# Routing and the last experts of a two-layer graph transformer in one block: tokens ordered by one-hot products on TensorE, rows gathered instead of scattered

## The chip, the cores and the metric

The kernel runs on one core of one Trainium2 chip. Time is device time of that core in microseconds (us); less is better. The engines are TensorE (PE, with its weight loads as PEld), VectorE (DVE), ScalarE (ACT), GpSimd (POOL) and SyncE (SP, which here only issues DMAs). They run independently and wait for one another by semaphores.

## The reference

A graph of 6250 nodes with 256 features goes through two layers. Each adds to x a graph convolution or attention, a linear-attention mixer, and then a feed-forward part in which each node is sent to one of 8 experts. The change concerns only the last feed-forward part, on `h = layernorm(x)`:

```python
H = jax.nn.gelu(xf @ W1 + b1, approximate=False)          # 256 -> 1024, the same for all experts
probs = jax.nn.softmax((H @ Wg + bg) / TEMP, axis=-1)     # 8 experts
assign = jnp.argmax(probs, axis=-1)
for e in range(Wd.shape[0]):
    y = H @ Wd[e] + bd[e]                                 # 1024 -> 256, the expert's own
    sel = (assign == e)[:, None]
    out = out + jnp.where(sel, probs[:, e:e + 1] * y, 0.0)
```

No expert has a limit on its tokens. All is float32.

## The kernel before

The kernel is a row of stages. Each is a block in which every engine has its own program; the next block starts when all engines have finished and the DMAs that the block waits for have landed. The 6250 rows are padded to 6272, 49 blocks (`NB`) of 128. The chip's memory holds blocks of rows, one row to a partition. The last stages are these:

- `stage_tail` (L2917): seven groups of seven blocks. It finishes the attention, normalises each row into `xn`, stores x to `out` (L2974), turns the rows on PE, computes H for all rows and from it the logits of the 8 experts. Its last PE work is 49 small products of 8 columns (L3120), its last instruction the bias add on DVE (L3069).
- `stage_route` (L1436) with `capacity=None`: a chain of dependent DVE instructions on 128 x 392 (49 blocks by 8 experts). It finds each row's expert, its probability, and with two products on PE (with a triangle `before` and with `ones`) the row's place within its expert. Experts are padded to whole blocks of 128 slots, 56 blocks at most. L1539 to L1546 count, in 7 pairs of instructions, which expert owns each block (`block_expert`). L1562 writes the slot number of each row. The token number and the probability are put beside the row's 256 features, in columns 256 and 257.
- `stage_dispatch` (L1577): POOL issues 49 indirect DMAs (L1586), each scattering 128 rows of 258 numbers to their slots in the DRAM tensor `slots1`. Slots that no row fills must read as zero, so the prologue (L803) has stored zeros to `slots1`.
- `stage_experts1` (L3150): SP loads W1 and b1 (L3180), POOL the 8 expert matrices, 8 MB in all, and their biases (L3194, L3196). PE and DVE wait for all of them before their first instruction (`dloaded`). Then come 8 groups of 7 blocks. A group is loaded from `slots1` by one DMA (L3186), turned on PE (`turn`, L3221, 14 transposes), multiplied by W1 (`first`, L3231, 64 instructions), put through Gelu on ACT (L3269), multiplied by the expert's matrix (`second`, L3246, 112 instructions, the expert chosen by a register), biased on DVE (L3312), scaled by the probability on ACT (L3273) and added to `out` by an indirect DMA of POOL for each block (L3201). PE's order is `first(n)`, `turn(n + 1)`, `second(n)`. PE and ACT run most groups in a hardware loop (`staggered`, `in_pairs`).

A product of two float32 matrices counts as two PE instructions in the trace, a transpose as one.

Of the kernel before, what the change touches and what calls it, by code (L numbers as in the profile page):

```python
# [1435 lines left out]
def stage_route(nc, k, name, logits, rows, to_slot, capacity=None, block_expert=None):  # L1436

    SLOTS = EXPERTS * NB
    with ExitStack() as ctx:
        sb, ps, sem = allocators(nc, ctx, name)
        prob = sb("prob", [P, NB])
        token = sb("token", [P, NB], i32)
        best = sb("best", [P, NB])
        hot = sb("hot", [P, NB, EXPERTS])  # L1450
        exps = sb("exps", [P, NB, EXPERTS])
        code = sb("code", [P, EXPERTS])
        codes = sb("codes", [P, NB, EXPERTS])
        first = sb("first", [P, NB])
        tot = sb("tot", [P, NB, EXPERTS])
        run = sb("run", [P, NB, EXPERTS])
        zero = sb("zero", [P, NB])
        pos = sb("pos", [P, NB])
        slot = sb("slot", [P, NB])
        kept = sb("kept", [P, NB])  # L1460
        away = sb("away", [P, NB])
        size = sb("size", [P, EXPERTS])
        size_i = sb("size_i", [P, EXPERTS], i32)
        ends = sb("ends", [P, EXPERTS])
        below = sb("below", [P, P])
        owner = sb("owner", [P, P])
        p_in = ps("p_in", [P, 512])
        p_tot = ps("p_tot", [P, 512])
        v, exped, counted, numbered = sem("v"), sem("exped"), sem("counted"), sem("numbered")
        flat = lambda t: t[:, :, :].rearrange("p b e -> p (b e)")  # L1470
        wide = lambda t: t[:, :].unsqueeze(2).to_broadcast([P, NB, EXPERTS])
        with nc.Block() as block:
            @block.gpsimd
            def _(pool):
                nc.gpsimd.iota(token[:, :], pattern=[[P, NB]], base=1, channel_multiplier=1).then_inc(numbered, 1)

            @block.tensor
            def _(pe):
                pe.wait_ge(v, 8)
                nc.tensor.matmul(p_in[:, 0:SLOTS], k.before[:, :], flat(hot), start=True, stop=True)  # L1480
                nc.tensor.matmul(p_tot[:, 0:SLOTS], k.ones[:, :], flat(hot), start=True, stop=True).then_inc(counted, 1)

            @block.scalar
            def _(act):
                act.wait_ge(v, 3)
                nc.scalar.activation(flat(exps), flat(exps), ACT.Exp).then_inc(exped, 1)

            @block.vector
            def _(dve):
                nc.vector.tensor_reduce(best[:, :], logits[:, :, :], AX.X, ALU.max).then_inc(v, 1)  # L1490
                nc.vector.tensor_scalar(code[:, :], k.iota[:, 0:EXPERTS], -float(EXPERTS), None, ALU.add).then_inc(v, 1)
                dve.wait_ge(v, 2)
                nc.vector.tensor_tensor(exps[:, :, :], logits[:, :, :], wide(best), ALU.subtract).then_inc(v, 1)
                nc.vector.tensor_tensor(hot[:, :, :], logits[:, :, :], wide(best), ALU.is_equal).then_inc(v, 1)
                dve.wait_ge(v, 4)

                nc.vector.tensor_tensor(codes[:, :, :], hot[:, :, :], code[:, :].unsqueeze(1).to_broadcast([P, NB, EXPERTS]),
                                        ALU.mult).then_inc(v, 1)
# [1651 lines left out]
def stage_experts1(nc, k, rows, w1, b1, wd, bd, block_expert, out):  # L3150

    groups = SLOT_GROUPS
    with ExitStack() as ctx:
# [23 lines left out]
        with nc.Block() as block:  # L3177
            @block.sync
            def _(sp):
# [7 lines left out]
                for n in range(groups):  # L3187
                    load(n, n % 2)
# [268 lines left out]
```

## Time and profile before

| | |
|---|---|
| median of 3 runs | 6631.54 us (6629.08 to 6635.96) |
| the profiled execution's own time | 6630.43 us |
| its span, first to last instruction | 6628.7 us |
| busy: PE, DVE, POOL, ACT | 67%, 59%, 55%, 34% |
| `stage_tail` | 5763 to 6054 us |
| `stage_route` | 6054 to 6073 us |
| `stage_dispatch` | 6074 to 6143 us |
| `stage_experts1` | 6143 to 6628.7 us |

Times in rows are us from the start of the span. A row of the timeline reads: start, duration, engine, line, operation, output<-inputs, shapes, number of merged instructions; in brackets how long the engine was idle ahead of it, and what ended that. A clock of 1.00 is 2.4 GHz for TensorE, 0.50 is 1.2 GHz.

### The profile page before, as it was taken

What the parts mean: (1) busy time and instruction counts of PE and PEld (TensorE: products, weight loads), DVE (VectorE), ACT (ScalarE), POOL (GpSimd) and SP (SyncE); (2) the same over time, 40 slices, a digit from 0 to 9 for tenths busy, and PEclk for the clock granted to TensorE, in tenths of its full rate; (3) what the DMA queues carried; (4) which work ended last, traced back from release to release, by engine and by line L of the source; (5) the groups of instructions that cost most, each with busy time, mean ns of one, the idle gap of its engine ahead of it and who ended that gap; (6) DMA issues with size and microseconds to landing.
All of it is one profiled execution on the core that took longest, in us unless ns stands there. A gap on an engine that the chain in (4) does not pass through costs nothing. (4 is left out here: it accounts for less than half of the span.)

```text
span 6628.7 us, 83384 instructions
## 1 busy us (share of the span) xinstructions
PE 4454.5 (67%) x16290; PEld 2992.8 (45%) x16291; DVE 3929.2 (59%) x13256; ACT 2274.1 (34%) x7945; POOL 3618.4 (55%) x3644
## 2 busy tenths in 40 slices
PE   2477777655555676995467777774466666595699
PEld 2354555444444465663234444443344444342466
DVE  9655566455555564334477777776677888762010
ACT  1233333100000022221177777774344455341122
POOL 0477777367777722121667777735777777402211
PEclk5688888877778797997777777776677777797899
DMA  4333333233333332334644444424444444411321
GB/s 176 109 110 111 109 111 110 75 101 103 103 104 103 104 102 74 76 79 107 185 120 115 117 114 117 115 65 83 129 126 129 129 129 130 130 56 41 101 37 19
DMA packets 405092, 688.98 MB, mean 104 GB/s; under 512 B 88152, under 2 KB 285124, under 8 KB 403249
## 3 DMA queue, kind: packets, MB, share of 16 engines
q0 software_dynamic: 183536, 466.73, 26.7%
q1 hardware_dynamic: 207136, 212.10, 10.3%
q10 hardware_dynamic: 14112, 6.90, 0.5%
q8 instruction: 90, 1.47, 0.1%
q14 instruction: 218, 1.78, 0.1%
HBM read 557.40 MB, written 116.41 MB: 102 GB/s over the span
## 5 line engine op out<-in xcount | busy, mean ns | idle before, releaser
L2200 POOL DMA_INDIRECT gat_rows<-table,src_idx x1664 | 1651.9, 993 | 603.2 <-issue 443.0
L157 POOL DMA_INDIRECT conv_rows<-table,tile_src x1568 | 1504.7, 960 | 816.2 <-issue 467.5
L2263 PE MATMUL gat_bank<-gat_rows,gat_hot 128*128 128x264 f32 (+1 forms) x3328 | 1312.6, 533 | 551.9 <-DVE acc L2132 376.3
L191 PE MATMUL conv_part<-conv_rows,conv_hot 128*128 x3328 | 1093.5, 497 | 696.0 <-POOLq L150 610.3
L191 PEld LDWEIGHTS conv_part<-conv_rows,conv_hot 128*128 128x128 f32 x3328 | 822.3, 256 | 976.0 <-issue 818.5
L228 DVE TENSOR_TENSOR acc<-acc,conv_part 128x256 f32 x1664 | 701.5, 422 | 848.3 <-PE conv_part L191 724.3
L2307 ACT ACTIVATE gat_rows<-gat_rows 128x64 f32<-128x64 f32 (+1 forms) x4160 | 1164.1, 365 | 0.1
L2263 PEld LDWEIGHTS gat_bank<-gat_rows,gat_hot 128*128 128x128 f32 x3328 | 754.1, 254 | 894.0 <-DVE acc L2132 575.0
L2132 DVE TENSOR_TENSOR acc<-acc,gat_bank 128x264 f32 (+1 forms) x1664 | 703.1, 423 | 372.3 <-PE gat_bank L2263 215.1
L215 DVE TENSOR_SCALAR conv_hot<-iota,lane,weight 128x128 f32<-128x128 f32 x1664 | 448.1, 358 | 5.7 <-PEq L91 5.7
L1413 ACT ACTIVATE mid_xt<-mid_pt 128x512 f32<-128x512 f32 x49 | 29.1, 596 | 1090.7 <-PE mid_pt L1250 1090.7
L483 ACT ACTIVATE mix_sq<-mix_kv 128x64 f32<-128x64 f32 x800 | 165.1, 272 | 536.4 <-PE mix_kv L446 536.4
L2109 DVE TENSOR_SCALAR gat_hot<-iota,lane 128x128 f32<-128x128 f32 x1664 | 346.2, 288 | 0.3 <-DVE acc L2041 0.2
L1654 POOL DMA_INDIRECT x<-experts_y,experts_ids x64 | 100.4, 1569 | 394.2 <-DVE experts_y L1769 384.4
L3201 POOL DMA_INDIRECT out<-experts_y,experts_ids x56 | 86.4, 1543 | 383.1 <-ACT experts_y L3273 383.1
L2274 ACT ACTIVATE gat_kept_share<-gat_grown 1x4 f32<-1x4 f32 (+1 forms) x102 | 20.7, 203 | 643.3 <-DVE gat_grown L2088 643.3
L1690 PE MATMUL experts_py<-experts_w,xn 128*128 128x256 f32 x1024 | 222.3, 379 | 0.0
L1680 PE MATMUL experts_ph<-experts_xt,experts_w 128*128 128x512 f32 x512 | 221.7, 593 | 0.0
L3246 PE MATMUL experts_py<-experts_wd,experts_ht 128*128 x896 | 207.6, 396 | 10.1 <-issue 10.1
L1690 PEld LDWEIGHTS experts_py<-experts_w,xn 128*128 128x128 f32 x1024 | 194.0, 190 | 26.5 <-issue 0.5
L3246 PEld LDWEIGHTS experts_py<-experts_wd,experts_ht 128*128 128x128 f32 x896 | 178.3, 200 | 38.3 <-issue 12.1
L3231 PE MATMUL experts_ph<-experts_xt,experts_w 128*128 128x448 f32 x512 | 194.5, 541 | 0.0
(552 smaller groups left out, 5896.3 us busy)
## 6 DMA issues: line engine op xcount, KB each, us to landing
gat_rows<-table,src_idx POOLq DMA_INDIRECT x1664
conv_rows<-table,tile_src POOLq DMA_INDIRECT x1568, 2.8
experts_w<-in_L_ffn_w SPq DMA_DIRECT2D x16, 1024.0 KB, 11.0
table<-acc SPq DMA_DIRECT2D x14, 896.0 KB
gat_rec<-record SPq DMA_DIRECT2D x52, 160.2 KB
experts_x<-slots SPq DMA_DIRECT2D x8, 1032.0 KB, 6.2
slots<-prep_zeros SPq DMA_DIRECT2D x8, 1024.0 KB
experts_wd<-in_L_ffn_Wd POOLq DMA_DIRECT2D x8, 1024.0 KB
```

What stands on the lines that cost most here:

```text
L157: nc.gpsimd.indirect_dma_start(out=rows[:, t % RINGT, :], out_offset=None, in_=table, in_offset=bass.IndirectOffsetOnAxis(ap=k.tile_src[:, ...
L191: nc.tensor.matmul(part[j % BANKS][:, 0:D], hot[:, h, j, :], rows[:, bass.ds(slots[j], 1), :].rearrange("p a d -> p (a d)"), start=True, s ...
L215: last = nc.vector.tensor_scalar(hot[:, h, j, :], k.iota[:, :], k.lane[:, bass.ds(s + j, 1)], weights[:, bass.ds(s + j, 1)], ALU.is_equal, ...
L228: nc.vector.tensor_tensor(a, a, part[j % BANKS][:, 0:D].unsqueeze(1), ALU.add).then_inc(added, 1)
L1680: last = nc.tensor.matmul(ph[f % 4][:, 0:HW], w1_sb[:, h, c, f * P:(f + 1) * P], xt[:, c, half * HW:(half + 1) * HW], start=(c == 0), stop ...
L1690: last = nc.tensor.matmul(py[t % 2][:, 0:D], ht[:, f, t * P:(t + 1) * P], w2_sb[:, h, f, :], start=(f == 0), stop=(f == FC - 1))
L2109: last = nc.vector.tensor_scalar(hot[:, n % 2, j, :], k.iota[:, :], k.lane[:, G * n + j:G * n + j + 1], None, ALU.is_equal)
L2132: nc.vector.tensor_tensor(to, to, bank[j % BANKS][:, 0:ROW].unsqueeze(1), ALU.add).then_inc(added, 1)
L2200: nc.gpsimd.indirect_dma_start(out=rows[:, s % SLOTS, :], out_offset=None, in_=table, in_offset=bass.IndirectOffsetOnAxis(ap=k.src_idx[:, ...
L2263: nc.tensor.matmul(bank[s % BANKS][:, 0:ROW], hot[:, s // G % 2, s % G, :], rows[:, s % SLOTS, :], start=True, stop=True).then_inc(multipl ...
L2307: nc.scalar.activation(row[:, h, 0:W - 2], row[:, h, 0:W - 2], ACT.Copy, scale=row[:, h, W - 2:W - 1]).then_inc(scaled, 1)
L3246: last = nc.tensor.matmul(py[(t + h) % 2][:, 0:D], ht[:, f, t * P:(t + 1) * P], wd_sb[:, bass.ds(experts[t], 1), f * D:(f + 1) * D].rearra ...
```

## The change

Routing, dispatch and experts become one block, `stage_experts1`; `stage_route` and `stage_dispatch` are gone.

- The tail stores `xn` to the DRAM tensor `xn_rows`, one DMA of 896 KB for each of its 7 groups, on SP.
- `slots1` is gone, and with it its 8 clearing stores of 903 KB in the prologue.
- The new block starts with the loads of W1, the biases and the 8 expert matrices, all on SP.
- The routing arithmetic stands in that block. From a row's slot number it makes two one-hots: which of 128 rows of a block (`row_hot`, 49 x 128 x 128), and which of 56 blocks (`values`, 49 x 56), the latter once times the token number (DVE) and once times the probability (ACT, 49 copies). PE sums over the 49 blocks the products `row_hot[b]` by `values[b]`, 112 columns each. The sum holds, for each slot, the token that goes there and its probability; an empty slot holds zero.
- POOL then gathers each group's 7 blocks of rows from `xn_rows` by token number (7 indirect DMAs for a group; an empty slot takes row 0, and its result goes to rows behind the output). Gathers of group n + 2 stand on POOL behind the scatters of group n.
- The count of each block's owner stands on DVE behind all that. Only `second(0)` on PE and the first bias adds on DVE wait for the expert matrices.
- The loops of PE and ACT over the groups are written out.

```diff
@@ stage_tail, SP
                     sp.wait_ge(summed, (g + 1) * CG)
                     sp.dma_start(in_blocks(out)[:, b, :], acc[:, b, 0:D]).then_inc(stored, 16)
-                sp.wait_ge(stored, 16 * NG)
+                    sp.wait_ge(normed, (g + 1) * CG)
+                    sp.dma_start(in_blocks(xn_out)[:, b, :], xn[:, b, :]).then_inc(stored, 16)
+                sp.wait_ge(stored, 16 * 2 * NG)
@@ stage_experts1, SP
-                def load(n, h):
-                    sp.wait_ge(turned, GB * n + GB)
-                    sp.wait_ge(named, n + 1)
-                    sp.dma_start(x_sb[:, h, :, :], rows[:, bass.ds(GB * n, GB), :]).then_inc(loaded[h], 16)
-                for n in range(groups):
-                    load(n, n % 2)
+                sp.dma_start(bd_sb[:, :, :], bd.rearrange("e (a n) -> a e n", a=1).to_broadcast([P, EXPERTS, D])).then_inc(dloaded, 16)
+                for e in range(EXPERTS):
+                    sp.dma_start(wd_sb[:, e, :].rearrange("p (f n) -> p f n", n=D),
+                                 wd[e].rearrange("(f p) n -> p f n", p=P)).then_inc(dloaded, 16)
@@ stage_experts1, POOL
+                def gather(n, h):
+                    pool.wait_ge(turned, GB * n + GB)
+                    for t in range(GB):
+                        j = GB * n + t
+                        nc.gpsimd.indirect_dma_start(
+                            out=x_sb[:, h, t, :], out_offset=None, in_=xn,
+                            in_offset=bass.IndirectOffsetOnAxis(ap=from_i[:, j:j + 1], axis=0)).then_inc(gathered[h], 16)
...
+                pool.wait_ge(placed, 1)
+                gather(0, 0)
+                gather(1, 1)
                 for n in range(groups):
                     send(n, n % 2)
+                    if n + 2 < groups:
+                        gather(n + 2, n % 2)
@@ stage_experts1, PE
+                pe.wait_ge(chosen, 1)
+                nc.tensor.matmul(py[0][:, 0:SLOTS], k.before[:, :], flat(hot), start=True, stop=True)
+                nc.tensor.matmul(py[1][:, 0:SLOTS], k.ones[:, :], flat(hot), start=True, stop=True).then_inc(counted, 1)
+                pe.wait_ge(weighted, NB)
+                for b in range(NB):
+                    pe.wait_ge(rows_hot, b // CG + 1)
+                    last = nc.tensor.matmul(pt[:, 0, 0:2 * BLOCKS], row_hot[:, b, :], values[:, b, :, :].rearrange("p a q -> p (a q)"),
+                                            start=(b == 0), stop=(b == NB - 1))
+                last.then_inc(summed, 1)
+                pe.wait_ge(valued, 2)
                 pe.sem_inc(turned, 2 * GB)
                 pe.wait_ge(wloaded, 32)
-                pe.wait_ge(dloaded, 16 * (1 + EXPERTS))
...
                 def second(n, h):
+                    if n == 0:
+                        pe.wait_ge(dloaded, 16 * (1 + EXPERTS))
+                        pe.wait_ge(owned, 1)
@@ stage_experts1, ACT
+                act.wait_ge(blocks_hot, 2)
+                for b in range(NB):
+                    nc.scalar.activation(values[:, b, 1, :], values[:, b, 1, :], ACT.Copy, scale=prob[:, b:b + 1]).then_inc(weighted, 1)
@@ stage_experts1, DVE, behind the row's slot number pos_i
+                nc.vector.tensor_tensor(values[:, :, 1, :], k.iota[:, 0:BLOCKS].unsqueeze(1).to_broadcast([P, NB, BLOCKS]),
+                                        at_block[:, :].unsqueeze(2).to_broadcast([P, NB, BLOCKS]), ALU.is_equal).then_inc(blocks_hot, 1)
+                dve.wait_ge(blocks_hot, 1)
+                nc.vector.tensor_tensor(values[:, :, 0, :], values[:, :, 1, :],
+                                        token[:, :].unsqueeze(2).to_broadcast([P, NB, BLOCKS]), ALU.mult).then_inc(blocks_hot, 1)
+                for g in range(NG):
+                    b = slice(g * CG, (g + 1) * CG)
+                    nc.vector.tensor_tensor(row_hot[:, b, :], k.iota[:, :].unsqueeze(1).to_broadcast([P, CG, P]),
+                                            at_row[:, b].unsqueeze(2).to_broadcast([P, CG, P]), ALU.is_equal).then_inc(rows_hot, 1)
+                dve.wait_ge(summed, 1)
+                then(nc.vector.tensor_copy(raw[:, :], pt[:, 0, 0:BLOCKS]))
+                nc.vector.tensor_copy(probs[:, :], pt[:, 0, BLOCKS:2 * BLOCKS]).then_inc(valued, 1)
+                settle()
+                nc.vector.tensor_scalar(from_i[:, :], raw[:, :], -1.0, 0.0, ALU.add, ALU.max).then_inc(placed, 1)
```

On TensorE, between the end of the tail (`tail_pt`, the products of 8 columns) and the first group of the experts, before:

```order
L3120 MATMUL tail_pt<-tail_pick,tail_raw_logits 128x8 x49
L2954 UNCONDITIONAL_BRANCH
L1477 UNCONDITIONAL_BRANCH
L1480 MATMUL route1_p_in<-route1_hot,before 128x392
L1481 MATMUL route1_p_tot<-route1_hot,ones 128x392
L1472 UNCONDITIONAL_BRANCH
L3210 UNCONDITIONAL_BRANCH
L3221 MATMUL experts1_pt<-ident,experts1_x 128x128 x14
```

And now; `experts1_ht` holds the row one-hots at first and `experts1_xy` the block one-hots, later the rows x and the results y:

```order
L2965 MATMUL tail_pt<-tail_pick,tail_raw_logits 128x8 x49
L2797 UNCONDITIONAL_BRANCH
L3084 UNCONDITIONAL_BRANCH
L3087 MATMUL experts1_py0<-experts1_hot,before 128x392
L3088 MATMUL experts1_py1<-experts1_hot,ones 128x392
L3092 MATMUL experts1_pt<-experts1_xy,experts1_ht 128x112 x49
L3104 MATMUL experts1_pt<-ident,experts1_xy 128x128 x14
```

Two changes of block (a pair of branches each) have become one, and the 49 products of 112 columns stand ahead of the first transposes.

On GpSimd, from the dispatch to the end, before:

```order
L1586 DMA slots<-xn,to_slot 7168x258 x49
L1582 UNCONDITIONAL_BRANCH
L90 ISA
L3190 UNCONDITIONAL_BRANCH
L3192 IOTA experts_dump_i 128x56
L3194 DMA experts_bd<-in_L_ffn_bd 128x2048
L3196 DMA experts_wd<-in_L_ffn_Wd 128x8x256 x8
L3201 DMA out<-experts_y,experts_ids 13440x256 x56
```

And now, up to the scatters of the third group:

```order
L3055 IOTA experts_token_i 128x49
L3056 IOTA experts_dump_i 128x56
L3062 DMA experts_xy<-xn_rows,experts_from_i 128x256 x14
L3070 DMA out<-experts_xy,experts_ids 13440x256 x7
L3062 DMA experts_xy<-xn_rows,experts_from_i 128x256 x7
L3070 DMA out<-experts_xy,experts_ids 13440x256 x7
L3062 DMA experts_xy<-xn_rows,experts_from_i 128x256 x7
L3070 DMA out<-experts_xy,experts_ids 13440x256 x7
```

The 49 scatters and the weight loads have left POOL; 56 gathers stand between its scatters into `out`.

## Rows read from the trace of the kernel before

**Rows 1.** Busy time by stage: us, then each engine, granted clock, DMA share, GB/s.

```profile
6054.00:6074.00 20.00, 2.98 (x4) 1.18 (x4) 15.12 (x51) 1.81 (x2) 0.17 (x1) 0.50 0.00 0
6074.00:6143.00 69.00, 0.00 (x0) 0.00 (x0) 0.00 (x0) 0.00 (x0) 47.89 (x49) 0.50 0.26 94
6143.00:6180.00 37.00, 0.00 (x0) 0.00 (x0) 0.19 (x1) 1.28 (x1) 7.85 (x10) 0.50 0.98 334
6180.00:6618.00 438.00, 421.38 (x1520) 288.75 (x1520) 47.27 (x135) 112.90 (x186) 84.88 (x55) 0.96 0.19 29
```

**Rows 2.** The chain of waits, 6143 to 6240: start, duration, what.

```profile
6150.57 29.94 DMA experts_wd<-in_L_ffn_Wd
...
6180.60 0.68 PE experts_pt L3221 x2
```

**Rows 3.** Timeline, all engines, around the routing: start, us, engine, line, operation.

```profile
6035.49 17.40 PE L3120 MATMUL tail_pt<-tail_pick,tail_raw_logits 128*128 128x8 f32 x98 [0.75 <-DVE tail_raw_logits L3055]
...
6054.45 0.56 DVE L1490 TENSOR_REDUCE route_best<-logits 128x49 f32<-128x392 f32 x1 [0.96 <-PEq L91]
...
6061.10 0.57 DVE L1516 COPY route_tot<-route_p_tot 128x392 f32<-128x392 f32 x1 [1.81 <-PE route_p_tot L1481]
...
6072.46 0.19 DVE L1562 CAST to_slot<-route_pos 128x49 int32<-128x49 f32 x1
```

**Rows 4.** Timeline, SyncE queue, start of the expert stage.

```profile
6143.29 0.38 SPq L3180 DMA_DIRECT2D experts_w<-in_L_ffn_W  x1
```

**Rows 5.** Instruction groups of the last part: count, busy us, mean ns, idle.

```profile
L1544 DVE TENSOR_TENSOR route_owner<-route_owner,route_below 128x128 f32<-128x128 f32 x7 | 2.0, 292 | 0.2
```

**Rows 6.** Timeline, VectorE: tensor products of 392 and of 896 elements.

```profile
20.98 1.08 DVE L939 TENSOR_TENSOR prep_step_blk<-prep_iota_sf,prep_step_tile 128x896 f32<-128x896 f32 x1
...
6071.26 0.57 DVE L1557 TENSOR_TENSOR route_run<-route_run,route_hot 128x392 f32<-128x392 f32 x1
```

**Rows 7.** Timeline, ScalarE, first attention stage: scaled copies of 64 elements.

```profile
3401.12 5.83 ACT L2307 ACTIVATE gat_rows<-gat_rows 128x64 f32<-128x64 f32 x24
```

**Rows 8.** Timeline, TensorE: 128-column work at low and full clock.

```profile
46.82 0.47 PE L1070 MATMUL prep_psB<-ident,prep_got_dstf 128*128 128x128 f32 x1 [18.33 <-DVE prep_got_dstf L963]
...
51.14 0.42 PE L1072 MATMUL prep_psA<-ident,prep_got_srcf 128*128 128x128 f32 x1
...
452.97 1.05 PE L439 MATMUL mix_dots<-mix_kc,mix_vs 128*128 128x128 f32 x8
```

**Rows 9.** Busy time by stretch, first 12 us of the expert stage.

```profile
6180.00:6186.00 6.00, 5.02 (x16) 3.11 (x17) 3.15 (x10) 0.00 (x0) 0.00 (x0) 0.50 0.00 0
6186.00:6192.00 6.00, 6.00 (x17) 2.94 (x16) 0.00 (x0) 2.13 (x4) 0.00 (x0) 0.97 0.53 157
```

**Rows 10.** Timeline, GpSimd gather beside VectorE, second attention stage.

```profile
5718.44 0.95 POOL L2200 DMA_INDIRECT gat_rows<-table,src_idx  x1 [0.30 <-issue]
...
5718.82 0.62 DVE L2109 TENSOR_SCALAR gat_hot<-iota,lane 128x128 f32<-128x128 f32 x2
```

**Rows 11.** Line 157, convolution gathers: from issue to landing.

```profile
DMA to landing us min/median/max: 2.7/2.8/4.6
```

**Rows 12.** The chain of waits, TensorE in the expert groups.

```profile
6239.89 24.05 PE experts_ph L3231 x64
...
6593.95 24.19 PE experts_py L3246 x112
```

**Rows 13.** Instruction groups of the last part: second products, all eight groups.

```profile
L3246 PE MATMUL experts_py<-experts_wd,experts_ht 128*128 x896 | 207.6, 396 | 10.1 <-issue 10.1
```

**Rows 14.** Timeline, GpSimd, last scatter of the first group.

```profile
6241.28 1.54 POOL L3201 DMA_INDIRECT out<-experts_y,experts_ids  x1 [1.91 <-ACT experts_y L3273]
```

**Rows 15.** Timeline, VectorE, last normalisation of the tail.

```profile
5997.34 2.35 DVE L3039 TENSOR_SCALAR xn<-acc,tail_mean,tail_rn 128x256 f32<-128x256 f32 x7
```

**Rows 16.** Timeline, prologue: clearing stores, then the first use of the gather.

```profile
15.95 26.66 SPq L871 DMA_DIRECT2D slots<-prep_zeros  x24
...
44.72 1.06 DVE L962 CAST prep_got_srcf<-prep_got 128x896 f32<-128x896 int32 x1
```

More of the change, by code:

```diff
@@ L3147, in _, with stage_experts1 @@
                     activate(n, 1, range(FC - 2, FC))
-def stage_experts1(nc, k, rows, w1, b1, wd, bd, block_expert, out):
+def stage_experts1(nc, k, logits, xn, w1, b1, wd, bd, block_expert, out):
     groups = SLOT_GROUPS
+    BLOCKS = groups * GB
+    SLOTS = EXPERTS * NB
     with ExitStack() as ctx:
@@ new lines, in _ @@
+                then(nc.vector.memset(zero[:, :], 0.0))
+                dve.wait_ge(exped, 1)
+                then(nc.vector.tensor_reduce(prob[:, :], exps[:, :, :], AX.X, ALU.add))
+                settle()
+                then(nc.vector.reciprocal(prob[:, :], prob[:, :]))
+                dve.wait_ge(numbered, 2)
+                then(nc.vector.tensor_copy(token[:, :], token_i[:, :]))
+                then(nc.vector.tensor_copy(dump[:, :], dump_i[:, :]))
+                dve.wait_ge(counted, 1)
@@ new lines, in _ @@
+                then(nc.vector.tensor_copy(flat(tot), py[1][:, 0:SLOTS]))
+                settle()
+                for e in range(EXPERTS):
+                    then(nc.vector.tensor_tensor_scan(run[:, :, e], tot[:, :, e], zero[:, :], 0.0, ALU.add, ALU.add))
+                settle()
+                then(nc.vector.tensor_tensor(flat(tot), py[0][:, 0:SLOTS], flat(tot), ALU.subtract))
+                then(nc.vector.tensor_scalar(size[:, :], run[:, NB - 1, :], float(P - 1), None, ALU.add))
+                settle()
@@ new lines, in _ @@
+                then(nc.vector.tensor_copy(size_i[:, :], size[:, :]))
+                then(nc.vector.tensor_tensor(run[:, :, :], run[:, :, :], tot[:, :, :], ALU.add))
+                settle()
+                then(nc.vector.tensor_single_scalar(size_i[:, :], size_i[:, :], 7, op=ALU.arith_shift_right))
+                settle()
+                then(nc.vector.tensor_copy(size[:, :], size_i[:, :]))
+                settle()
+                then(nc.vector.tensor_tensor_scan(ends[:, :], size[:, :], zero[:, 0:EXPERTS], 0.0, ALU.add, ALU.add))
@@ new lines, in _ @@
+                settle()
+                then(nc.vector.tensor_tensor(starts[:, :], ends[:, :], size[:, :], ALU.subtract))
+                settle()
+                then(nc.vector.tensor_scalar(starts[:, :], starts[:, :], float(P), None, ALU.mult))
+                settle()
+                then(nc.vector.tensor_tensor(run[:, :, :], run[:, :, :], each(starts), ALU.add))
+                settle()
+                then(nc.vector.tensor_tensor(run[:, :, :], run[:, :, :], hot[:, :, :], ALU.mult))
@@ new lines, in _ @@
+                then(nc.vector.memset(owner[:, :], 0.0))
+                for e in range(EXPERTS - 1):
+                    settle()
+                    then(nc.vector.tensor_scalar(below[:, :], k.iota[:, :], ends[:, e:e + 1], None, ALU.is_ge))
+                    settle()
+                    then(nc.vector.tensor_tensor(owner[:, :], owner[:, :], below[:, :], ALU.add))
+                settle()
+                nc.vector.tensor_copy(block_expert[:, :], owner[0:1, 0:P // 2]).then_inc(owned, 1)
```

263 lines of the change are left out of this document (80 added, 183 removed).

## The prediction

> **What bounds the kernel now.** I read first the stages' busy times, to see where every engine stands still. Between the tail and the last experts nobody works much [rows 1]: in the 20 us of the routing DVE alone is busy, in the 69 us of the dispatch only POOL (49 instructions, 47.9 us), in the next 37 us only the DMA engines (share 0.98, 334 GB/s). From 6180 on PE is busy 421 of 438 us. So the end of the kernel is PE's work behind 6180.6, and what sets that start is worth its full length. Then I read the chain of waits: PE's first transpose at 6180.60 is released by the DMA of the expert matrices, 29.94 us of pure transfer behind their last issue [rows 2]. Those loads couldn't start sooner, since they are in a block that opens when the scatters have landed. The timeline gives the marks of the routing [rows 3]: last products of the tail from 6035.49 for 17.40 us, first routing instruction at 6054.45, the counts back from PE at 6061.10, the slot numbers ready at 6072.46 + 0.19 = 6072.65. The expert stage opens at 6143.29 [rows 4]. So 126 us pass between 6054.45 and 6180.60 with PE all but idle, in series: route 18, dispatch 71, weights 37.
>
> **The change part by part.** I date each step of the new block from 6054.45, since the tail ahead of it keeps its PE work.
>
> Weights. W1, the biases and the matrices (10 MB) are now issued by SP at 6054.5. Before, 10 MB and two loads of x (12 MB) took 37 us [rows 1, 4]; 10 MB at 334 GB/s is 31 us, so all is there at about 6087. They are needed by second(0), some 28 us behind PE's first transpose. They come off the path; the 37 us end at nothing else but the routing.
>
> Routing. Up to 6061.10 the chain is the same. Then 6072.65 - 6061.10 = 11.55 us remain, of which the 7 pairs that count the owners take 7 x (2 x 0.29 + 0.07) = 4.6 us [rows 5] and move behind the gather's indices; with their memset 4.8. That leaves 6.8 us, to 6067.9; a cast, a shift, an and, and two casts in place of one cast, each about 0.19 like L1562 [rows 3] and partly overlapped, make it 6068.5.
>
> Block one-hots. Two DVE operations of 49 x 56 = 2744 elements. The same form costs 0.57 us at 392 and 1.08 at 896 elements [rows 6]: 1.01 ns an element, so 1.08 + 1848 x 0.00101 = 2.95 us each (3.3 if scaled straight). Both: 6.0, to 6074.5. The 7 row one-hots of 896 elements (7.6 us, to 6082) run beside ACT and are hidden by it.
>
> Probability copies. 49 on ACT, 56 elements each. 24 back-to-back scaled copies of 64 elements took 5.83 us, 0.243 each [rows 7]: 11.9 us, to 6086.6 with the last one's drain. PE waits for all 49, so they are on the path in full.
> The Trainium skill, "ScalarE: Activation LUTs", Rules for kernel authors, budgets about 0.3 us per ACTIVATE plus 0.83 ns an element. By that rule the copies would be 49 x 0.346 = 17.0 us and the end 5 us later; the trace's 0.243 disagrees, and I go by the trace.
>
> Products. 49 float32 products of 112 columns are 98 instructions. At clock 0.50, 128 columns went at (51.14 - 46.82)/20 = 0.216 us from start to start, 21 transposes; at full clock 8 instructions took 1.05 us, 0.131 each with the last one's drain [rows 8]. For 112 columns that is 0.189 and 0.115. PE has stood still by then, and the clock was 0.50 in the idle stretches [rows 1] and for the first 6 us of the expert stage, then 0.97 [rows 9]. I take 6 us at the low clock (32 instructions) and 66 x 0.115 = 7.6: 13.6 us, to 6100.2. Bounds: all at full clock 11.3, all at 0.50 18.5 (as in the 8-column products, which stayed low).
>
> Indices. Three DVE operations of 56 elements at 0.2, then two more and the semaphores to PE and POOL: 1.5 us, to 6101.7.
>
> Gather. POOL issues a gather every 0.95 + 0.30 = 1.25 us [rows 10]; the seventh starts at 6101.7 + 7.5 = 6109.2. From issue to landing such a gather takes 2.7 to 4.6 us, median 2.8 [rows 11]; I take 3.3: 6112.5. Gather(1) follows on POOL until 6121, long before turn(1). The owner count on DVE (4.8 us) ends near 6107, hidden under the gather; without that cover it would be in full on the path.
> The Trainium skill, "SBUF — State Buffer", Who interferes with whom, says that a DVE tensor_scalar may hold a port that GpSimd needs to write the descriptors of its DMAs, and that it then blocks fully. Seven of the owner operations are of that kind, so by the rule gather(0) would end up to 2 us later. In the trace a gather is issued in 0.95 us with such an operation running beside it [rows 10], so I add nothing.
>
> PE then starts at 6112.5 instead of 6180.6: 68.1 us earlier.
>
> Steady state. A group is first (24.05 us), turn with its gaps, second (24.19 in the last group) [rows 12]; the eight seconds sum to 207.6 us [rows 13], 26.0 on average, so 14 us in all go to a lower clock after the gaps, and may vary. Nothing on PE changes but that the groups are written out; the last groups were so already, and went at 24.19, no slower than looped ones. The rows of a group came by one DMA before; now gather(n + 2) waits on POOL behind the scatters of group n. The last scatter of group 0 starts at 6241.28 [rows 14], 1.4 us after second(0) ended at 6239.89, and lasts 1.54; seven gathers later, at +2.9 + 0.3 + 7.5 = +10.7, the last is issued, at +13.5 to +15.3 it has landed. turn(n + 2) comes after first(n + 1), 24.05 us behind the same mark. The cover is 9 us; so nothing.
>
> Tail and prologue. The 7 stores of xn (6.4 MB in 290 us) stand on SP ahead of the own-row load of the group after next, which waits for DVE's later work anyway. The last is issued when the last normalisation ends at 5997.34 + 2.35 = 5999.7 [rows 15] and lands long before 6053; zero. In the prologue 7.4 MB of clearing stores go (8 of 24 DMAs) [rows 16], but DVE, the busy engine there, reaches the gathered edges at 44.72 without a wait, so what could land earlier gains at most a few us; I take zero.
>
> **Sum.** 6628.7 - 68.1 = 6560.6 us of span; the profiled execution's own time is 1.7 us above its span (6630.43), so 6562.3. The median of the runs is 1.1 us above that execution: 6563.
>
> The bounds of this sum: towards faster, products at full clock 2.3, landing at 2.7 us 0.6, dips of the clock 14, prologue perhaps 3; towards slower, products all at the low clock 4.9, one-hots 0.7, landing 1.3, deeper dips of the same size 14. They do not all fall together; 6550 to 6580 covers what is likely of them.
>
> **Rivals.**
> (a) Late gathers. What is behind second(n) on POOL takes longer than 24 us, and PE waits in turn(n + 2) for six groups. For it: an eighth of the 7168 slots is empty and reads row 0, so many reads of one row, which the rows of before don't show; and the scatters add their rows on the way to memory in the same queue. Against it: the gathers of before keep a pace of 1.25 us [rows 10], and nothing is lost until that is 2.9. If gathers went at the 3.45 us from one scatter to the next [rows 14], the last would be issued at +3.2 + 6 x 3.45 = +23.9 and land at +27.2, 3.2 us late in each of six groups: 19 us, and 6 x (3.45 - 1.25) = 13 more in gather(0). That leaves 36 of the 68 us: 6595.
> (b) The same mechanism on the other side. It turns the change slower when six waits and the first gather eat 68 us: with p from one gather to the next, 6 x (3.2 + 6p + 3.3 - 24) + 6 x (p - 1.25) = 68, so p = 4.3 us. At 5 us it costs 98, so 6661. Nothing in the rows is near that for a gather.
> (c) PE's clock profits. With a gap of 12 us instead of 120 ahead of the groups, and other phases of the gaps, the 14 us of dips and the low-clock start go: 6548.
> (d) The change doesn't do what it says: PE still stands until the matrices are there. That they are asked for 89 us earlier speaks against it; if their transfer ran at half speed beside the routing, they would land at 6117, still before second(0). It costs nothing until 2.7 times as slow.
>
> **Chances.** Forecast 0.83 (own range 6552 to 6576), (a) 0.06, (b) 0.02, (c) 0.08, (d) 0.01. Less than 0.2% (13 us) cannot be told from no change in this kernel. Faster by more: 0.96; within it: 0.015; slower: 0.025. The range is 6550 to 6580: it takes in part of (c) and leaves (a) out.
>
> **What would show it.** In the profile of the changed kernel: the matrices landed by about 6090; the last ACT copy near 6086 and the first product right behind it; 98 instructions in 11 to 18 us; first gather near 6102, PE's first transpose near 6112; no wait of a transpose for a gather behind the first; 437 us from the first transpose to PE's end as before. Wrong would be a first transpose behind 6120, or TensorE waiting for gathers in every group, or groups that are longer though PE waits for nothing.

## The result, and the profile after

| | before | after |
|---|---|---|
| median | 6630.31 us (6625.49 to 6635.96, 4 runs) | 6551.35 us (6550.68 to 6552.70, 4 runs) |
| profiled execution: own time, span | 6630.43, 6628.7 us | 6550.68, 6549.0 us |
| tail begins (its bias load on SP) | 5762.48 | 5750.92 |
| first routing instruction | 6054.45 | 6042.89 |
| PE's first transpose of the experts | 6180.60 | 6100.03 |
| from there to the end | 448.1 us | 449.0 us |

The ratio is 0.9884 (95% interval 0.9872 to 0.9896): 79 us faster, 11 more than the 68 of the forecast. The median lies 11.6 us below the forecast 6563, 1.4 inside the range of 6550 to 6580 and just outside the forecast's own 6552 to 6576. The table already says where the extra time is. From the first routing instruction to the end the kernel took 574.25 us and now takes 506.11: 68.1 us less, the sum of the forecast. The other 11.6 us of the two profiles are there before the first changed instruction of the tail runs.

The timeline of the changed kernel around the routing, which answers [rows 3]:

```profile
6042.89 0.56 DVE L3179 TENSOR_REDUCE experts_best<-logits 128x49 f32<-128x392 f32 x1 [0.87 <-PEq L91]
...
6049.48 0.57 DVE L3199 COPY experts_tot<-experts_py 128x392 f32<-128x392 f32 x1 [1.96 <-PE experts_py L3088]
...
6056.47 3.02 DVE L3234 TENSOR_TENSOR experts_xy<-iota,experts_at_block 128x2744 f32<-128x2744 f32 x1
6059.52 3.02 DVE L3237 TENSOR_TENSOR experts_xy<-experts_xy,experts_token 128x2744 f32<-128x2744 f32 x1
6062.45 7.09 DVE L3241 TENSOR_TENSOR experts_ht<-iota,experts_at_row 128x896 f32<-128x896 f32 x7
6062.57 11.48 ACT L3153 ACTIVATE experts_xy<-experts_xy,experts_prob 128x56 f32<-128x56 f32 x49 [17.88 <-DVE experts_xy L3237]
6074.10 13.64 PE L3092 MATMUL experts_pt<-experts_xy,experts_ht 128*128 128x112 f32 x98 [24.66 <-ACT experts_xy L3153]
6087.78 0.21 DVE L3244 COPY experts_raw<-experts_pt 128x56 f32<-128x56 f32 x1 [18.23 <-PE experts_pt L3092]
...
6089.46 1.03 POOL L3062 DMA_INDIRECT experts_xy<-xn_rows,experts_from_i  x1 [46.29 <-PEq L3096]
...
6090.08 0.45 DVE L3255 TENSOR_SCALAR experts_below<-iota,experts_ends 128x128 f32<-128x128 f32 x1
...
6097.07 0.94 POOL L3062 DMA_INDIRECT experts_xy<-xn_rows,experts_from_i  x1 [0.30 <-issue]
...
6100.03 1.09 PE L3104 MATMUL experts_pt<-ident,experts_xy 128*128 128x128 f32 x4 [12.29 <-DMA experts_xy<-xn_rows,experts_from_i]
```

The reader sees a chain in which one engine hands over to the next: DVE's one-hots, ACT's 49 copies, PE's 98 products, DVE's indices, POOL's gathers, the landing. Each bracket names the one before it.

The same stretch by stage, in the columns of [rows 1]:

```profile
6042.89:6062.89 20.00, 2.98 (x4) 1.18 (x4) 17.32 (x41) 2.09 (x4) 0.28 (x2) 0.50 1.00 336
6062.89:6073.00 10.11, 0.00 (x0) 0.00 (x0) 6.66 (x7) 10.11 (x45) 0.00 (x0) 0.50 1.09 348
6073.00:6078.00 5.00, 3.90 (x18) 3.90 (x19) 0.00 (x0) 1.05 (x5) 0.00 (x0) 0.50 0.18 54
6078.00:6083.00 5.00, 5.00 (x41) 5.00 (x41) 0.00 (x0) 0.00 (x0) 0.00 (x0) 0.87 0.00 0
6083.00:6088.00 5.00, 4.74 (x43) 4.56 (x41) 0.22 (x2) 0.00 (x0) 0.00 (x0) 1.00 0.00 0
```

The DMA share is 1.00 and more for the first 30 us and then falls: the 10 MB of weights land near 6074, beside the routing, where before they had 37 us to themselves. PE's products begin at a granted clock of 0.50 and end at 1.00.

Behind the first transpose, the instruction groups and the waits (who waited <- for what: us in total, times, longest), with [rows 13, 14] as their counterparts:

```profile
L3132 PE MATMUL experts_py<-experts_wd,experts_ht 128*128 x896 | 206.5, 395 | 9.6 <-issue 9.6
PE experts_pt L3104 <- DMA experts_xy<-xn_rows,experts_from_i: 12.3, 1, 12.3
```

```profile
6161.28 1.55 POOL L3070 DMA_INDIRECT out<-experts_xy,experts_ids  x1 [1.91 <-ACT experts_xy L3165]
6163.13 1.01 POOL L3062 DMA_INDIRECT experts_xy<-xn_rows,experts_from_i  x1 [0.30 <-issue]
...
6170.73 0.95 POOL L3062 DMA_INDIRECT experts_xy<-xn_rows,experts_from_i  x1 [0.30 <-issue]
```

PE waits for a gather once, ahead of the first group. The last of the seven gathers behind group 0's scatters starts at 6170.73 and, with a landing of 2.9 us, is there near 6173.6. The turn that reads them starts in the chain of waits at

```profile
6159.89 24.05 PE experts_ph L3114 x64
6183.95 0.23 PE experts_pt L3104 x2
```

so 10 us of cover are left, 9 in the forecast.

### The profile page after: what moved, and what is told of

Read it like the earlier page. It is cut to its first block and busy times, and to the rows that moved or that the text cites. A ratio compares the mean times of both kernels' runs of the same rounds, so it can differ in the third digit from the quotient of the medians.

```text
span 6549.0 us, 83147 instructions
## 1 busy us (share of the span) xinstructions
PE 4479.6 (68%) x16388; PEld 3012.2 (46%) x16389; DVE 3943.3 (60%) x13248; ACT 2282.8 (35%) x7991; POOL 3610.3 (55%) x3642
## 5 line engine op out<-in xcount | busy, mean ns | idle before, releaser
L3070 POOL DMA_INDIRECT out<-experts_xy,experts_ids x56 | 87.2, 1557 | 291.9 <-ACT experts_xy L3165 291.9
L3132 PE MATMUL experts_py<-experts_wd,experts_ht 128*128 x896 | 206.5, 395 | 9.6 <-issue 9.6
L3132 PEld LDWEIGHTS experts_py<-experts_wd,experts_ht 128*128 128x128 f32 x896 | 177.6, 199 | 37.6 <-issue 11.6
```

The source lines that it names most:

```text
L3132: last = nc.tensor.matmul(py[(t + h) % 2][:, 0:D], ht[:, f, t * P:(t + 1) * P], wd_sb[:, bass.ds(experts[t], 1), f * D:(f + 1) * D].rearra ...
```

## Experiments

Twelve kernels ran in four jobs, each job on another chip and with its own runs of the kernel before. Each line of the table has its parts from its own profile: where the tail begins, the first routing instruction (R), from R to PE's first transpose, from that to the end of the span. "Ahead" is the median less the part from R on: the typical length of what lies ahead of the routing. The kernel before has 574.25 us from R on in its profile, which is used for its lines in all jobs.

| job | kernel | median | ratio to before (95%) | tail | R | R to transpose | to end | from R | ahead |
|---|---|---|---|---|---|---|---|---|---|
| 0 | before | 6630.3 | | 5762.5 | 6054.5 | 126.2 | 448.1 | 574.3 | 6056.1 |
| 0 | after | 6551.4 | 0.9884 (0.9872, 0.9896) | 5750.9 | 6042.9 | 57.1 | 449.0 | 506.1 | 6045.2 |
| 1 | before | 6637.3 | | | | | | | 6063.0 |
| 1 | e1 clears back | 6563.2 | 0.9889 (0.9872, 0.9905) | 5763.9 | 6055.9 | 56.8 | 448.5 | 505.3 | 6057.9 |
| 1 | e2 before, logits outer | 6636.0 | 1.0002 (0.9992, 1.0011) | 5766.6 | 6058.9 | 125.6 | 449.5 | 575.1 | 6060.9 |
| 1 | e3 weights late | 6563.7 | 0.9886 (0.9870, 0.9903) | 5769.2 | 6060.8 | 60.2 | 445.8 | 505.9 | 6057.8 |
| 1 | e4 scale on DVE | 6547.6 | 0.9862 (0.9846, 0.9879) | 5760.0 | 6052.1 | 50.0 | 449.2 | 499.2 | 6048.4 |
| 2 | before | 6631.0 | | | | | | | 6056.8 |
| 2 | e5 weights before turn | 6582.8 | 0.9923 (0.9906, 0.9940) | 5757.2 | 6049.0 | 79.5 | 449.2 | 528.7 | 6054.1 |
| 2 | e6 owner first | 6561.2 | 0.9898 (0.9882, 0.9915) | 5752.9 | 6044.8 | 61.2 | 448.3 | 509.5 | 6051.7 |
| 2 | e7 grouped | 6543.6 | 0.9872 (0.9856, 0.9889) | 5760.7 | 6052.7 | 43.1 | 445.8 | 488.9 | 6054.7 |
| 2 | e8 grouped, split | 6537.0 | 0.9864 (0.9848, 0.9881) | 5752.8 | 6044.5 | 40.1 | 448.3 | 488.4 | 6048.6 |
| 3 | before | 6630.5 | | | | | | | 6056.3 |
| 3 | r1 after again | 6559.5 | 0.9895 (0.9879, 0.9912) | 5757.6 | 6049.8 | 57.5 | 449.2 | 506.6 | 6052.9 |
| 3 | r2 clears back again | 6561.0 | 0.9895 (0.9878, 0.9911) | 5765.7 | 6057.5 | 56.8 | 448.6 | 505.4 | 6055.6 |
| 3 | r3 grouped, split, again | 6536.1 | 0.9857 (0.9841, 0.9874) | 5760.3 | 6052.4 | 39.9 | 448.4 | 488.3 | 6047.8 |
| 4 | before | 6633.3 | | | | | | | 6059.1 |
| 4 | e9 clears threefold | 6564.8 | 0.9904 (0.9887, 0.9920) | 5764.1 | 6054.7 | 57.3 | 449.5 | 506.8 | 6058.0 |

Read the columns before the rows. "From R" repeats within 1 us for a repeated kernel (506.1 and 506.6; 505.3 and 505.4; 488.4 and 488.3), and from the tail's begin to R every profile has 290.6 to 292.3 us. The tail's begin itself lies anywhere in 18 us. So an edit of the last part is judged by its part, to about 1 us, where the total tells 10. The totals that the expectations of e3 to e7 name are reckoned from after's 6551 us, which the changed kernel did not reach again; they lie from 4 us (e4) to some 10 us (e3) under the measured medians, since what lies ahead of the routing took longer in those runs.

### The last part: where the 68 us are

**e3, weights asked late.** SP's wait stands ahead of the loads:

```diff
+                sp.wait_ge(summed, 1)
                 sp.dma_start(bd_sb[:, :, :], ...).then_inc(dloaded, 16)
```

> After with the queue of the expert weights (10 MB) held until the one-hot products are summed, about 45 us after the first routing instruction; their wait on TensorE stays ahead of the first seconds. Theory (the weights only have to land before the first group's second multiplication, about 32 us behind the first transpose): landed about 31 us after the sum, 0 to +3 us against after (6551 us), the gathers of the first two groups (14 x 128 KB) slowed beside them. Rival (the early issue is itself worth the time): weights late by contention with the gathers, +10 us or more.

**e5, as late, and waited for where the kernel before waits.** One line more:

```diff
                 pe.wait_ge(wloaded, 32)
+                pe.wait_ge(dloaded, 16 * (1 + EXPERTS))
                 def turn(n, h):
```

> After with the expert weights asked for when the one-hot products are summed (45 us behind the first routing instruction) and waited for by TensorE ahead of the first transposes, which is the place of the wait before the change. With the run before it (asked as late, waited for at the first second multiplication) it tells the place of the wait from the time of the issue. Theory: 10.5 MB at 334 to 349 GB/s take 30 to 31 us, with 14 gathers of 128 KB beside them up to 5 more, so the first transpose comes 31 to 36 us behind the sum instead of 12.3: +19 to +24 us against after, 6570 to 6575 us. Rival (PE's later steps are paced by something else and take it back): below +10 us.

The timeline of e3, from its last gather of the first group on:

```profile
6114.98 0.95 POOL L3063 DMA_INDIRECT experts_xy<-xn_rows,experts_from_i  x1 [0.30 <-issue]
...
6120.95 1.09 PE L3105 MATMUL experts_pt<-ident,experts_xy 128*128 128x128 f32 x4 [15.31 <-DMA experts_xy<-xn_rows,experts_from_i]
...
6124.89 24.22 PE L3115 MATMUL experts_ph<-experts_xt,experts_w 128*128 128x448 f32 x64
...
6153.30 24.43 PE L3133 MATMUL experts_py<-experts_wd,experts_ht 128*128 x112 [1.03 <-issue]
```

Its chain of waits has the landing of that gather:

```profile
6114.98 5.88 DMA experts_xy<-xn_rows,experts_from_i
```

And of e5:

```profile
6103.15 0.95 POOL L3063 DMA_INDIRECT experts_xy<-xn_rows,experts_from_i  x1 [0.30 <-issue]
...
6128.49 1.09 PE L3106 MATMUL experts_pt<-ident,experts_xy 128*128 128x128 f32 x4 [34.68 <-DMA experts_wd<-in_L_ffn_Wd]
```

In both the weights go out 45 us behind R. With the wait ahead of the transposes PE stands 34.68 us and the part from R grows by 22.6 us (19 to 24 expected); with the wait at the second multiplication it is the same as after's to 0.2 us. So with the wait moved, the loads can go out 45 us later at a cost of at most 3 us at the first transpose. The reverse holds too, by after's own rows: with the early issue the weights are there near 6074, 26 us ahead of the first transpose at 6100, so the wait could have stayed ahead of the transposes. Either of the two moves takes the weights off the path, and only when both are undone (e5) do some 23 us come back. (That the early issue alone would do is argued from after's rows; no run has it.) e3's loads show in one row: the seventh gather lands 5.88 us after its start instead of 2.86 (the chain of each), since 10 MB go beside it, and PE starts 3.0 us later. It is back by the end of the first group, of which after's timeline shows:

```profile
6104.17 25.41 PE L3114 MATMUL experts_ph<-experts_xt,experts_w 128*128 128x448 f32 x64
...
6133.77 26.12 PE L3132 MATMUL experts_py<-experts_wd,experts_ht 128*128 x112 [1.02 <-issue]
```

25.41 against 24.22 and 26.12 against 24.43 us: 2.9 us, and the granted clock goes with it. At the head of the second multiplication it is 0.60 in after and 1.00 in e3 (columns as in [rows 1], after first):

```profile
6133.77:6138.00 4.23, 4.23 (x12) 3.44 (x13) 0.00 (x0) 0.00 (x0) 0.00 (x0) 0.60 0.00 0
6153.30:6157.50 4.20, 4.20 (x19) 3.71 (x20) 0.34 (x1) 0.00 (x0) 0.00 (x0) 1.00 0.00 0
```

That the later start caused it is not shown; e7 below has the same two fast pieces after an earlier start. So e3's equal end is in part luck: without the faster clock it would have been some 3 us behind.

**e6, the owner count back ahead of the slot numbers.** The memset, the seven pairs and the cast go from behind `ids` to before `starts`.

> After with the count of each block's expert (one memset, 14 small VectorE instructions and a copy, about 5 us) moved from behind the gather's indices to ahead of the slot numbers, where it stood before the change. Theory: it is on the path there, so all that follows shifts by its length: +4.8 us, 6556 us. Rival (hidden anyway, or DVE's release beside the gathers gives some back): within 2 us of after.

The timeline of e6:

```profile
6055.12 0.17 DVE L3214 TENSOR_TENSOR_SCAN experts_ends<-experts_size,experts_zero 128x8 f32<-128x8 f32 x1
...
6060.23 0.15 DVE L3224 TENSOR_TENSOR experts_starts<-experts_ends,experts_size 128x8 f32<-128x8 f32 x1
...
6080.92 12.94 PE L3092 MATMUL experts_pt<-experts_xy,experts_ht 128*128 128x112 f32 x98 [29.55 <-ACT experts_xy L3153]
...
6095.57 1.03 POOL L3062 DMA_INDIRECT experts_xy<-xn_rows,experts_from_i  x1 [50.48 <-PEq L3096]
```

From `ends` to `starts` 5.11 us pass, 0.21 in after: 4.9 us, as expected. The 98 products took 12.94 us where after's took 13.64, so the first transpose is 4.1 us later and the end 3.4: the expectation holds within 1.4 us, and hiding the count was worth some 4 us.

**e4, the probability by one DVE operation.**

```diff
-                    nc.scalar.activation(values[:, b, 1, :], values[:, b, 1, :], ACT.Copy, scale=prob[:, b:b + 1])   # 49 times
+                nc.vector.tensor_tensor(values[:, :, 1, :], values[:, :, 1, :], prob[:, :].unsqueeze(2).to_broadcast(...), ALU.mult)
```

> After with the 49 copies that scale the block one-hots by the probability on ScalarE (11.5 us, between the block one-hots and the first product on TensorE) replaced by one VectorE multiplication over 128 x 49 x 56 elements, as the two others of 3.02 us, ahead of the row one-hots. Theory (ScalarE's copies are on the path, then the products run at the pace of TensorE): products begin 3 us after the block one-hots instead of 11.6, at the earliest when the first row one-hot is there (+4 us): about 7.3 us less than after (6544 us). Rival (the row one-hots, 7 x 1.0 us, or the low clock of TensorE's first products set the pace, so that less than half is gained): 6548 us or more.

The timeline of e4:

```profile
6071.76 3.02 DVE L3237 TENSOR_TENSOR experts_xy<-experts_xy,experts_prob 128x2744 f32<-128x2744 f32 x1
6074.70 7.10 DVE L3241 TENSOR_TENSOR experts_ht<-iota,experts_at_row 128x896 f32<-128x896 f32 x7
6075.93 13.90 PE L3092 MATMUL experts_pt<-experts_xy,experts_ht 128*128 128x112 f32 x98 [17.29 <-DVE experts_ht L3241]
```

6.9 us less from R on (7.3 expected). ACT's copies were on the path in full; now PE's first product waits for the first row one-hot (the bracket), and then goes at its own pace, 13.90 us.

**e7, all of it in groups of seven blocks.**

```diff
+                for g in range(NG):
+                    b = slice(g * CG, (g + 1) * CG)
+                    # is_equal into values[:, b, 1, :]; times token into values[:, b, 0, :]; row_hot[:, b, :]
 # ACT: wait_ge(blocks_hot, 2 * (b // CG + 1)) at each seventh copy, not once
 # PE: wait_ge(weighted, (b // CG + 1) * CG) at each block, not all 49 ahead of the first
```

> After with the one-hots made in seven groups of seven blocks (block one-hot, token one-hot, row one-hot of a group each), ScalarE's 49 scaling copies and TensorE's 98 products following group by group rather than each behind the whole. Theory: VectorE makes a group in about 1.9 us, ScalarE needs 1.65 us and TensorE 1.1 to 1.9 us for one, so all three end within 3 us of VectorE's 13.1 us plus its starts: products summed about 16.5 us after the first one-hot instead of 31.2: -13 to -15 us, 6537 us. Rival (small instructions cost more than their share, or TensorE stays at its low clock between the groups): -5 us or less.

**e8, and the first gather split.** Four gathers signal `early`; PE begins with them and waits for the other three at `t == 4`.

> The grouped one-hots as in the run before it, and the first gather's seven blocks on two semaphores: TensorE begins the first group's transposes when four of seven have landed, and waits for the rest ahead of the fifth. Theory: the gathers start 1.25 us apart, so the first transpose comes 3.75 us earlier and the first multiplication with it, unless the fifth block's wait takes it back (it may keep only what the three last gathers leave: three starts of 1.25 us against four transposes of some 0.6 us each): -1.5 to -3.75 us against the grouped kernel. Rival (the first half of the first multiplication needs four blocks only, but TensorE's program turns all seven first, so nothing is gained): 0.

The timeline of e7:

```profile
6066.27 0.57 DVE L3237 TENSOR_TENSOR experts_xy<-iota,experts_at_block 128x392 f32<-128x392 f32 x1
6066.87 0.57 DVE L3240 TENSOR_TENSOR experts_xy<-experts_xy,experts_token 128x392 f32<-128x392 f32 x1
6067.35 1.08 DVE L3242 TENSOR_TENSOR experts_ht<-iota,experts_at_row 128x896 f32<-128x896 f32 x1
6067.47 1.73 ACT L3154 ACTIVATE experts_xy<-experts_xy,experts_prob 128x56 f32<-128x56 f32 x7 [12.99 <-DVE experts_xy L3240]
...
6069.35 14.26 PE L3092 MATMUL experts_pt<-experts_xy,experts_ht 128*128 128x112 f32 x98 [10.11 <-ACT experts_xy L3154]
...
6083.65 0.22 DVE L3245 COPY experts_raw<-experts_pt 128x56 f32<-128x56 f32 x1 [2.73 <-PE experts_pt L3092]
```

The products are summed 17.4 us behind the first one-hot (16.5 expected), in after 31.3: 14.0 us earlier, and so is the first transpose. The end is 17.2 us earlier, since the first group has the same two fast pieces as e3. What sets the pace is mostly PE itself: its 98 products last 14.26 us, little more than the 13.64 they took when all was ready. DVE and ACT are hardly faster: a group from them every 2.08 us, ACT's last copy at 6081.67, 1.9 us ahead of the last product.

The timeline of e8, from the first transposes on:

```profile
6084.62 1.09 PE L3110 MATMUL experts_pt<-ident,experts_xy 128*128 128x128 f32 x4 [9.22 <-DMA experts_xy<-xn_rows,experts_from_i]
...
6087.67 1.89 PE L3110 MATMUL experts_pt<-ident,experts_xy 128*128 128x128 f32 x6 [0.67 <-DMA experts_xy<-xn_rows,experts_from_i]
...
6089.35 25.09 PE L3120 MATMUL experts_ph<-experts_xt,experts_w 128*128 128x448 f32 x64
```

The first transpose is 3.0 us earlier than in e7 and the first multiplication 2.2, the fifth block's wait costing 0.67. At the end 0.5 us is left, as this kernel's first group has the slow pieces again (25.09). The gain is real where it arises; at the end it is not told from none. The grouped, split kernel is still the best here:

> The kernel with grouped one-hots and split first gather, again, beside the unedited changed kernel: its part from the routing on was 488.4 against 506.1 us, so 16 to 18 us below it and about 88 us below before.

Measured: 23.4 us below the changed kernel beside it in the medians (6536.05 against 6559.48), more than the 16 to 18 expected, of which 18.3 in the part from R on; 94.5 below before, where 88 was expected.

### Ahead of the tail: the other 11.6 us

**e1 and r2, the clearing stores back** (the tensor `slots1` and its 8 stores, nothing reads it):

```diff
+    slots1 = dram("slots1", [SLOT_GROUPS * GB * P, XW])
-    to_clear = [slots[...] for e in range(EXPERTS)] + nodes
+    to_clear = [slots[...] for e in range(EXPERTS)] + [slots1[...] for e in range(SLOT_GROUPS)] + nodes
```

> After with the slots1 tensor declared again and its 8 clearing stores of zeros put back in the prologue (nothing reads it). Question: the changed kernel reaches the tail's first owner-index load 11.6 us earlier than before (5750.9 against 5762.5 us), ahead of all changed instructions. Theory A (the clears, or the place of the tensors in HBM behind slots1, made the difference): this kernel reaches the tail near 5762 and takes about 6563 us. Rival B (it is variation of the chip or of one execution, or the SBUF layout): it stays within 3 us of the changed kernel, 6551 us, tail reached near 5751. In both, the part from the first routing instruction to the end stays 506 us.

Here the result looks like theory A: 6563.2 us and the tail at 5763.9. But e3, without the stores, took 6563.7 in the same job and reached its tail at 5769.2. So e1 decides nothing.

**e2, the SBUF layout**: `logits1` in the outer scope of the kernel before.

> Before with one edit: the logits tile is allocated in the outer scope, ahead of everything, as the change has it, so that every later SBUF tile of layers 0 and 1 lies 1568 bytes per partition further on. Rival of theory A: the SBUF layout made the 11.6 us ahead of the tail; then this kernel takes about 6619 us, with the tail reached near 5751. If the layout is nothing: 6630 us, tail near 5762. From the first routing instruction to the end 574 us in both.

6636.0 against 6637.3: the layout makes no difference that these runs show.

**r1, the changed kernel again, r2 beside it.**

> The changed kernel once more, unedited, beside before and two variants on one chip. In the runs so far the part from the first routing instruction to the end kept its length to 1 us (before 574.3 and 575.1, after 506.1, with the clears back 505.3), while the start of the routing lay anywhere from 6042.9 to 6060.8 us in eight kernels of the changed family whose instructions up to there are the same, but for eight clearing stores in one. Theory: the 11.6 us upstream were variation of the execution, so that here the changed kernel comes out 68 to 74 us below before (about 6560 us against 6631), routing started near 6052. Rival: the change shortens the upstream part by about 11 us each time: 79 us or more below before.

> After with slots1 and its eight clearing stores back, again, now beside the unedited changed kernel. Theory (clears and layout are nothing): within 5 us of it. Rival (they cost): 8 us or more above it.

71.0 us below before instead of 79.0, with 67.6 of them behind R; r2 is 1.5 us above r1. The 11 us did not come back.

**e9, the stores threefold**: 24 of them for an unused tensor three times as large.

> After with 24 clearing stores (22 MB) of an unused tensor put into the prologue, three times what the change removed. Of the eight kernels without the clearing stores, all started the tail earlier, by median time less the part from the routing on, than before on the same chip: by 2 to 15 us, 6 on average; with the stores back it was 1 and 5. Theory (the stores cost the part ahead of the tail a few us): three times as many cost three times as much, so this kernel's upstream part is 8 us or more longer than before's, and it takes 60 us or less below before on the same chip. Rival (they cost nothing, execution and chip made the difference): the upstream part is within 3 us of before's, and it takes 66 to 72 us below before.

The timelines of SyncE and GpSimd, e9's prologue:

```profile
15.88 61.11 SPq L871 DMA_DIRECT2D slots<-prep_zeros  x40
...
231.39 0.95 POOL L157 DMA_INDIRECT conv_rows<-table,tile_src  x1 [199.66 <-POOLq L91]
```

The same in the changed kernel:

```profile
232.17 0.95 POOL L157 DMA_INDIRECT conv_rows<-table,tile_src  x1 [199.94 <-POOLq L91]
```

The 22 MB and the 16 other stores of that line keep SP's queue busy until 77 us, and the convolution's first gather still starts at 231.39, no later than without them. e9 is 68.6 us below before, and its part ahead 1.1 us shorter than before's. The stores cost nothing that these runs show.

The kept profiles also say where the spread arises. In all fourteen that first gather starts between 231.31 and 232.86 us; the 18 us at the tail's begin come later, where no clearing store runs. And they come and go: against before, the changed kernel is 5.9 us ahead at the load of `mid_w` (2357.77 against 2363.71), 6.1 ahead at that of `bn_bi` (4469.33 against 4475.43) and 11.6 at the tail; its repeat r1 is 4.6, 0.9 and 4.9 us ahead at the same three marks; e2, the kernel before with one tile elsewhere, is 5.1 ahead at the first and 4.1 behind at the tail.

What stays open: all nine lines without `slots1` have a shorter "ahead" than before on their chip, by 2 to 15 us, 6.7 on average; the three changed kernels with it are at 5.1, 0.7 and 1.1. It is not the stores. The marks above speak for variation from execution to execution; that `slots1` also moves the tensors behind it in HBM is a rival that no run here rules out.

## Why the prediction was right, and where it missed

Forecast and measured, in us behind the first routing instruction:

| step | forecast | after |
|---|---|---|
| slot numbers, block and row | 14.0 | 13.6 |
| two block one-hots (2 x 2.95; measured 2 x 3.02) | 20.0 | 19.7 |
| 49 ACT copies (11.9; measured 11.48) | 32.2 | 31.2 |
| 98 products (13.6; measured 13.64) | 45.8 | 44.9 |
| first gather starts | 47.2 | 46.6 |
| PE's first transpose | 58.0 | 57.1 |

- **What bounds it.** The forecast read 126 us between the routing's start and the first transpose, with PE idle, as worth their full length. That is shown: 69.0 us went there and 68.1 arrived at the end. That this is the forecast's 68.1 to the tenth is luck: the first transpose came 0.9 us earlier than forecast, and the part behind it took 0.9 us longer than before.
- **Weights.** Landed near 6074, 31 us behind R, as forecast (at 334 GB/s, 31 us are 10.5 MB, which the prediction rounds to 10). e3 and e5 give the finer answer: with the moved wait the early issue is worth 3 us at most, and with both undone 22.6 us come back.
- **One-hots.** The line through 392 and 896 elements, drawn on to 2744, gave 2.95 us, and 3.02 came.
- **ACT's copies.** 0.234 us each, 0.243 forecast. The Trainium skill, "ScalarE: Activation LUTs", Rules for kernel authors, budgets about 0.3 us plus 0.83 ns an element for one ACTIVATE. Charged in full for each of the 49, that is an estimate of 17.0 us; the measured 11.48 us shows that it can't be charged so for copies of 56 elements back to back. e4 shows that they were on the path in full.
- **Products.** 6 us at the low clock and the rest at full gave 13.6 us. The rows agree, with 0.50 until 6078, 0.87 to 6083 and 1.00 behind. In the other kernels it was 12.94 to 14.26, so the agreement to 0.04 us is luck. The prediction's aside that the tail's 8-column products "stayed low" is wrong: in the kernel before their granted clock was 1.00 from 6035.5 to 6039.5 us and 0.50 to 0.51 behind that. The sum did not rest on it.
- **Gather.** The landing took 2.86 us, not 3.3. The Trainium skill, "SBUF — State Buffer", Who interferes with whom, says that a DVE tensor_scalar can block the writing of GpSimd's descriptors. By seven operations of 0.29 us, up to 2 us were at stake. One of the seven lasted 0.45 us instead of 0.29 (in e4 and e7 too), but the seven gathers took 7.61 us from first start to last (6089.46 to 6097.07), and just as long in e6 (6095.57 to 6103.18), which has no owner operation beside them. No loss, as forecast.
- **Owner count hidden.** 4.8 us in the forecast; e6 puts it back on the path, where it takes 4.9 us, and loses 4.1 us at the first transpose and 3.4 at the end.
- **Steady state.** 449.0 against 448.1 us: nothing, as forecast. The gathers keep their pace of 1.25 us and land 10 us ahead of their turn, so rivals (a) and (b), which needed 2.9 us and 4.3 us from one gather to the next, are out. The dips of the clock stayed: the eight second multiplications sum to 206.5 us (207.6 before).
- **Rival (c)**, that PE's clock profits, is not what made the total come out near its 6548: the part behind the first transpose did not get shorter in after.
- **Tail.** 292.0 us in both: the xn stores are free.
- **The step that missed** is the level of the total. "Tail and prologue: zero" is right for the tail, and for the clearing stores even threefold; yet the profile after reached the tail 11.6 us sooner, and the forecast, resting on one execution of the part ahead, had no term for its spread. The tail's begin ranges over 18 us in kernels with the same instructions up to there but for clearing stores. A repeat of the changed kernel came at 6559.5 us, 4 us under the forecast. How near the total came is chance; what bears the prediction out is the part from R on.

## What to carry over

Where every engine idles between two stages, the stretch is worth its full length: price the chain that replaces it instruction by instruction, cut it into groups where it hands whole tiles from engine to engine (14 us more here), and put each wait where its data are first read: that, or the earlier issue, takes the weights off the path here. Judge an edit by the part between two marks of the timeline that enclose it, since the totals of a 6.6 ms kernel drift by 10 us from what lies ahead of them.

## What the runs showed of the hardware

- 10 MB of loads beside a gather doubled its landing (2.86 to 5.88 us) but not the pace at which GpSimd issues them (1.25 us).
- 22 MB more of stores from one queue delayed nothing in a prologue in which DVE is busy 197 of the first 230 us (first gather at 231.39 against 232.17 us).
- The first group's two multiplications took 24.22 and 24.43 us in two kernels (e3, e7) and 25.41 and 26.12 us in after, 2.9 us apart, though the kernels differ only ahead of them. Most others lie near after (24.9 to 25.8 and 25.9 to 26.1), and e5 has one of each (26.16 and 24.44). A gain of 3 us at the first transpose can vanish or double by it.
